# Transformer block on eight cores: keys copied by ScalarE instead of VectorE, and unread TensorE products in the first head, the last head and the second norm

## What was changed

ScalarE, which reads the transposed keys in PSUM for the sums of their squares, now also copies them to SBUF; VectorE did that before. `keep_warm` issues products of the identity with 256 columns of the normed input into a bank whose content nobody reads; `WARM` says how many stand before which steps of the first head and of the last, `WARM_NORM` how many in the second norm. The warm-up of the pipeline moves VectorE's first sums of gate rows (`last.0`) behind the convolutions. The orders of all engines and the use of the banks are rewritten.

```diff
 ORDER = {
     "pe":
...
     "act":
...
     "dve":
-        "Bc.6@3 D.11@1 D.12@1 D.13@1 conv.q.1@0 D.14@1 conv.q.2@0 D.15@1 last.0@0 conv.q.3@0 Ba.7@3 Bc.0@2 "
-        "conv.k.1@0 Ba.1@2 conv.k.2@0 conv.v1.1@1 conv.k.3@0 conv.v1.2@1 last.1@0 conv.v0.1@1 Y@4 X.1.0@1 Bc.1@2 "
-        "conv.v1.3@1 Ba.2@2 conv.v0.2@1 Bc.7@3 S@0 Bc.2@2 R.0@0 R.1@0 Ba.3@2 conv.v0.3@1 M.1.0@1 X.1.1@1 Bc.3@2 "
...
+        "last.0@0 D.11@1 Bc.6@3 D.12@1 D.13@1 Ba.7@3 D.14@1 conv.q.1@0 D.15@1 Bc.0@2 conv.q.2@0 conv.k.1@0 Ba.1@2 "
+        "conv.k.2@0 conv.v1.1@1 conv.k.3@0 conv.q.3@0 last.1@0 conv.v0.1@1 Bc.1@2 Y@4 Ba.2@2 conv.v1.2@1 X.1.0@1 "
+        "conv.v0.2@1 Bc.2@2 S@0 conv.v0.3@1 Ba.3@2 X.1.1@1 conv.v1.3@1 Bc.3@2 M.1.0@1 Ba.4@2 cols@0 Bc.7@3 KK.0@0 "
...
-LATER = {}
+LATER = {("last", 0): ("last", 1)}
...
+WARM = {(HQK - 1, (s, c)): 1 for s in ("Ba", "Bb", "Bc") for c in range(2, NCH)}
+WARM.update({(HQK - 1, ("O",)): 8, (HQK - 1, ("Y",)): 2})
+WARM.update({(0, (s, level, g)): 1 for s in ("X", "M") for level in range(1, LV + 1) for g in range(NG)})
+WARM.update({(0, ("R", 0)): 6, (0, ("KK", 0)): 1, (0, ("P", "v1", 0)): 2, (0, ("X", 1, 0)): 8})
+WARM_NORM = {"residual": 4, "squares": 5, "diagonal": 4, "scaled": 4}
...
+        def keep_warm(count, bank, moving):
+            for _ in range(count):
+                nc.tensor.matmul(bank, ident, moving, start=True, stop=True)
...
+            warm("squares")
...
+            warm("diagonal")
...
                 def step(n, s):
                     kind = s[0]
+                    keep_warm(WARM.get((n, s), 0), (bk1 if n == 0 else ta)[:, 0:OWN], hT[:, 0, 0:OWN])
...
                     elif kind == "R":
 
-                        ps, _ = content(n, s)
+                        ps, done = content(n, s)
                         evicted(act, n - 1, ("S",))
+                        all_of(act, s_sfull, 7, n - 3)
...
                         last.then_inc(s_ksum, 1)
+                        nc.scalar.activation(ktok[n % 3][:, 4 * s[1]:4 * s[1] + 4, :].rearrange("p c d -> p (c d)"),
+                                             ps[:], ACT.Copy).then_inc(done, 1)
...
-                    elif kind == "R":
-
-                        ps, done = content(n, s)
-                        all_of(dve, s_sfull, 7, n - 3)
-                        dve.wait_ge(s_ksum, 2 * n + s[1] + 1)
-                        v.tensor_copy(ktok[n % 3][:, 4 * s[1]:4 * s[1] + 4, :].rearrange("p c d -> p (c d)"),
-                                      ps[:]).then_inc(done, 1)
...
+                def warm(at):
+                    keep_warm(WARM_NORM[at], psB[:, 3, 0:OWN], hT[:, 0, SEQ - OWN:])
+
+                warm("residual")
+                ln_pe(pe, s_ln2, OWN, 1, means, x3, xsq, diag, psA, psB, lambda n: pe.wait_ge(s_x1, KT), warm=warm)
+                warm("scaled")
```

More of the change, by code:

```diff
@@ L77 @@
     "pe":
[4 rows of a table removed]
[4 rows of a table added]
     "act":
[4 rows of a table removed]
[4 rows of a table added]
     "dve":
[6 rows of a table removed]
[5 rows of a table added]
     "pool":
-        "KK.2@2 lower.0@3 lower.1@3 zero.1@2 KK.3@2 zero.0@2 diff.0@1 diff.1@1 X.1.0@2 S@1 X.1.1@2 Bc.6@4 KK.0@1 "
-        "KK.1@1 Bc.7@4",
+        "KK.0@1 KK.1@1 Bc.7@4 KK.2@1 KK.3@1 lower.1@2 lower.0@2 zero.1@1 diff.0@0 zero.0@1 diff.1@0 X.1.0@1 S@0 "
+        "X.1.1@1 Bc.6@3",
     "sp":
-        "N.3@2 NB@2 rows.0@1 rows.1@1 T.0@2 TL.0@2 T.1@2 TL.1@2 wz@3 weights@0 N.1@1 N.0@1 wo@4 N.2@1",
+        "N.3@2 NB@2 rows.0@1 rows.1@1 T.0@2 wz@4 T.1@2 TL.0@2 TL.1@2 weights@0 N.1@1 wo@4 N.0@1 N.2@1",
 }
 BANK_OF = (
-    "P.k.0:0 P.k.1:2 P.q.0:1 P.v0.0:0 P.v0.1:2 P.v1.0:2 P.v1.1:1 S:2 R.0:1 R.1:0 V.0:0 V.1:1 V.2:2 V.3:0 "
-    "KK.0:1 KK.1:2 KK.2:0 KK.3:2 X.1.0:0 X.1.1:1 X.2.0:1 X.2.1:0 X.3.0:2 X.3.1:1 Z:2 O:0 Y:1"
+    "P.k.0:0 P.k.1:2 P.q.0:1 P.v0.0:0 P.v0.1:2 P.v1.0:0 P.v1.1:1 S:1 R.0:2 R.1:2 V.0:1 V.1:0 V.2:0 V.3:0 "
+    "KK.0:1 KK.1:2 KK.2:0 KK.3:2 X.1.0:0 X.1.1:1 X.2.0:1 X.2.1:1 X.3.0:2 X.3.1:2 Z:0 O:0 Y:1"
 )
-LATER = {}
+LATER = {("last", 0): ("last", 1)}
 def key(word):
@@ L184, in layernorm_sems, with ln_pe @@
                     ("mean", "xc", "sq", "var", "ve", "sd", "newton", "diag", "wide", "xn", "h")}
-        def ln_pe(pe, s, blk, nblk, mean_w, src, xc_sq, diag, ps_mean, ps_var, ready, products=None):
+        def keep_warm(count, bank, moving):
+            for _ in range(count):
+                nc.tensor.matmul(bank, ident, moving, start=True, stop=True)
+        def ln_pe(pe, s, blk, nblk, mean_w, src, xc_sq, diag, ps_mean, ps_var, ready, products=None,
+                  warm=lambda at: None):
             for n in range(nblk):
@@ L1543, in _ @@
                 mm = nc.tensor.matmul
-                ln_pe(pe, s_ln2, OWN, 1, means, x3, xsq, diag, psA, psB, lambda n: pe.wait_ge(s_x1, KT))
+                def warm(at):
[3 more added lines that the diff above has]
+                warm("scaled")
                 pe.wait_ge(s_gate, 16)
```

## What the kernel has to compute

```python
h = layernorm(x) * (1 + ca) + sa
q, k, v, z, b, a = split(h @ W_qkvz.T, h @ W_ba.T)       # 16 heads of q, k; 32 of v, z
q, k, v = silu(causal_conv(q, k, v, conv_w))             # four taps
beta = sigmoid(b); g = -exp(A_log) * softplus(a + dt_bias)
q = rmsnorm(q) / HD;  k = rmsnorm(k) / sqrt(HD)
g = cumsum(g, within a chunk)
M = strictly_lower((k * beta) @ k.T * decay)             # for each head and chunk
T = solve_triangular(eye + M, eye)
v_c = T @ (v * beta);  k_cumdecay = T @ (k * beta * exp(g))
for c in chunks:                                         # the recurrence
    v_new = v_c - k_cumdecay @ state
    out   = (q * exp(g)) @ state + attn @ v_new
    state = state * exp(g_last) + (k * exp(g_last - g)).T @ v_new
x = x + ga * ((rmsnorm(out) * norm_w * silu(z)) @ W_out.T)
h = layernorm(x) * (1 + cb) + sb
x = x + gb * (top2_experts(h) + shared_expert(h))
```

## Baseline

| | before |
|---|---|
| time, median of three | 1002.74 us |
| time of the profiled execution | 1000.26 us |
| span of its slowest core | 998.7 us |
| TensorE busy | 849.0 us (85%) |
| VectorE busy | 780.6 us (78%) |
| ScalarE busy | 698.3 us (70%) |
| GpSimd busy | 483.6 us (48%) |
| mean granted TensorE clock of that core | 0.931 |

### Profiler output for the unedited kernel

The page is one execution under the profiler, slowest core; times in us unless marked ns, Lnnn a source line. Parts: engine busy times, 40 slices in busy tenths (PEclk is TensorE's granted clock), DMA queues, the critical chain, the costliest instruction groups (busy, mean ns, idle before and its releaser), DMA issues. The chain is left out here.

```text
span 998.7 us, 30251 instructions; the slowest of 8 cores (982.5 to 998.7 us)
## 1 busy us (share of the span) xinstructions
PE 849.0 (85%) x9168; PEld 655.4 (66%) x9168; DVE 780.6 (78%) x1867; ACT 698.3 (70%) x1722; POOL 483.6 (48%) x434
## 2 busy tenths in 40 slices
PE   6827488989898989898989898989898989777498
PEld 3714466767777667777777777677777776654276
DVE  2445988898989988989999989879989898732231
ACT  2324677797979787978797979777979796642131
POOL 5024655555555555555555656555656563210021
PEclk8556697999999999999999999999999999996699
DMA  6013333342434243434243434233434232100510
GB/s 173 1 48 90 48 93 70 78 89 68 90 68 89 67 88 69 91 68 88 68 80 79 89 69 89 68 70 86 80 78 91 68 68 29 33 23 6 174 63 11
DMA packets 229728, 72.29 MB, mean 72 GB/s; under 512 B 174889, under 2 KB 216873, under 8 KB 229572
## 3 DMA queue, kind: packets, MB, share of 16 engines
q1 hardware_dynamic: 229572, 70.36, 31.2%
HBM read 48.96 MB, written 21.36 MB: 70 GB/s over the span
## 5 line engine op out<-in xcount | busy, mean ns | idle before, releaser
L703 PE MATMUL pp<-hT,wq 128*128 128x512 f32 (+1 forms) x448 | 197.6, 578 | 2.2 <-DVE gb L1219 2.2
L1409 POOL TENSOR_TENSOR gb<-gb,columns 128x1024 f32<-128x1024 f32 x32 | 73.8, 2306 | 155.9 <-DVE last_sum L1179 155.9
L1171 DVE SCALAR_TENSOR_TENSOR vT<-raw_v,cw,vT 128x1024 f32<-128x1024 f32 x96 | 132.1, 1377 | 2.3 <-ACT vT L937 2.1
L703 PEld LDWEIGHTS pp<-hT,wq 128*128 128x128 f32 x448 | 86.1, 196 | 72.0 <-issue 67.5
L761 PE MATMUL pp<-T,N 128*128 128x64 f16 x2304 | 84.9, 194 | 32.0 <-DMA T<-block_inverses 24.2
L761 PEld LDWEIGHTS pp<-T,N 128*128 128x128 f16 x2304 | 78.9, 99 | 37.2 <-issue 36.6
L1420 POOL TENSOR_TENSOR N<-gb,N 128x512 f16<-128x512 f32 x64 | 74.5, 1166 | 47.9 <-ACT N L989 46.9
L1052 ACT ACTIVATE yl<-bk,slc 128x128 f32<-128x128 f32 x224 | 70.8, 374 | 35.8 <-PE bk L834 35.8
L795 PE MATMUL tb<-T_transposed,XI 128*128 128x64 f16 x2304 | 93.8, 193 | 1.1 <-ACT TT L1029 0.8
L814 PE MATMUL bk<-S,kT 128*128 128x256 f32 x224 | 73.8, 412 | 14.0 <-DVE S L1290 11.4
L843 PE MATMUL bk<-yl,ktok 128*128 128x256 f32 x224 | 74.7, 416 | 12.0 <-ACT yl L1052 11.1
(11 more groups left out here) (229 smaller groups left out, 2116.9 us busy)
## 6 DMA issues: line engine op xcount, KB each, us to landing
gb<-gate_rows SPq DMA_DIRECT2D x32, 512.0 KB, 4.8
n_rows<-gb SPq DMA_DIRECT2D x64, 256.0 KB, 2.8
wq<-in_wqkv SPq DMA_DIRECT2D x16, 512.0 KB, 3.3
block_inverses<-WH SPq DMA_DIRECT2D x32, 128.0 KB, 2.0
wz<-in_wz SPq DMA_DIRECT2D x16, 256.0 KB, 3.5
wo<-in_wo SPq DMA_DIRECT2D x16, 256.0 KB, 3.5
NB<-n_rows SPq DMA_DIRECT2D x16, 128.0 KB, 3.2
T<-block_inverses SPq DMA_DIRECT2D x128, 16.0 KB, 3.0
```

The lines of the kernel that those rows point to most:

```text
L703: last = mm(ps[:, 0:at.stop - at.start], wq[n % 2][:, kt, co:co + HD], hT[:, kt, at], start=(kt == 0), stop=(kt == KT - 1))
L1171: v.scalar_tensor_tensor(x, raw[t][:, k:k + x.shape[1]], w, x, ALU.mult, ALU.add).then_inc(s_conv[t], 1)
L1409: g_.tensor_tensor(gb[:, us, :], gb[:, us, :], columns[:, 0, n, us].unsqueeze(2).to_broadcast([P, GU, P]), ALU.subtract).then_inc(s_sub, 1)
```

## Forecast, written ahead of the run

The prediction took near-full VectorE and TensorE to bound the middle and a serial chain at a lowered clock the end. Savings of 10 (middle), 9 (end) and 5 us (start) made 24 us: 979 us, between 965 and 993.

## Measured

Slower: a run takes 3.5% more time than it did.

The kernel takes 1037.95 us (median of 4 runs, 1037.59 to 1039.27) against 1002.98 us before: a ratio of 1.0352, 95% interval 1.0332 to 1.0373. It is 35 us slower, where 24 us less were forecast.

The account below looks back on a forecast made before the run.

Parts of the forecast that it names:

- Two engines are near full, so VectorE's freed time is worth 0.7 us a head, 10 us.: Middle of the run: TensorE and VectorE near full; moving 1.36 us of copies per head saves 10 us over 14 heads.
- The rewritten orders may add to this or take from it; I put them at nothing.: Middle of the run: the new engine orders' effect on the pace of a head was counted as nothing.
- The unread products bring 9 us at the end.: Last head's chain, output product, second norm and router: a higher granted clock saves 5, 1.5 and 2.5 us, 9 in all.
- 5 us at the start.: First head: later gate sums save 2 to 3 us, products holding the clock in 100 to 125 us another 2 to 3.
- The case on the other side: Middle of the run: ScalarE's copy delays squares and evictions, 1.5 us a head, 21 us against 14 won; about 1015 us.

## Looking back

### Why the prediction was wrong

**The main cause.** The change is slower because its rewritten orders lengthen the pace of a head in the middle of the run from 48.9 to 51.5 us: 13 passes of 2.6 us more are 34 us, where the kernel is 35 us slower. (Filling the pipeline also takes 7 us longer, and the end gives 7.5 us back.) The other parts of the change are not the cause: with the copies cut to one column in the changed kernel the pace stayed at 51.4 us, and with the unread products and the later gate sums alone, in the orders of before, it was 49.0 us. The pace is a closed loop: the recurrence over chunks 1 to 7 of one head, whose end releases the projections' evictions of a newer head, behind which the recurrence of the next head stands on ScalarE. In these runs, what was put into a step of this loop came out in the pace. With VectorE's output step moved ahead of the recurrence's fifth chunk in the kernel before, nothing else changed, R (VectorE's part of Ba) of that chunk started 2.26 us later and the loop took 2.36 us more; the kernel was slower by a ratio of 1.036, about as much as by the whole change. The changed kernel has the same placement: the step from chunk 4 to 5 takes 11.1 us instead of 7.9, with R 3.1 us late instead of 0.3, behind key products (1.12 us), two steps of the inverse by levels and that output step (1.52 us). The other pieces of the loop change by -1.5 to +1.7 us each and add up to some -0.4 us. That this placement alone slows the changed kernel is not shown, since undoing it there gave back little (below).

**Two engines are near full, so VectorE's freed time is worth 0.7 us a head, 10 us.** This step failed. Busy shares of 92% on TensorE and VectorE looked like a limit by load; the limit was the serial loop, in which waits and work of others fill the engines between its links. With the copy alone moved to ScalarE, in the orders of before, the pace went from 48.9 to 50.6 us and the kernel was 2.0% slower, because the two copies of 0.61 us stand there ahead of the recurrence's scaling of chunk 2. In the change the copies stand where the loop does not feel them, as the run with the copies cut shows.

**"The rewritten orders may add to this or take from it; I put them at nothing."** This is the step that decided the sign: the orders cost 2.6 us a head. All engines' orders were in the diff, among them the places of the output's first half and of the last key products ahead of the fifth chunk, and the lateness of each link of the recurrence was to be had from the trace of before. The prediction looked at loads and at the ends, and not at what bounds a pass.

**The unread products bring 9 us at the end.** The mechanism was right, the size a little too large. TensorE's granted clock is 1.00 in 925 to 950 us, where the last head's chain runs now, instead of 0.68 in 900 to 925 us before, and a link of that chain (Ba to Bb of chunk 5) takes 1.53 us (949.49 to 951.02) instead of 2.05 (905.95 to 908.00 before). From R of chunk 1 of the last head to the end the change takes 106.0 us instead of 113.5, and so does the kernel of before with the products and the later gate sums alone: 7.5 us. Of these, 3.7 us lie in the chain up to Ba of chunk 7 (29.2 us instead of 32.9), where the prediction counted 5, and 3.8 us behind it, where it counted 4.

**5 us at the start.** With the products and the later gate sums alone the first head's R of chunk 1 came 3.5 us earlier (144.6 us instead of 148.1), but in that profiled run nothing of it was left at the third head's. TensorE's granted clock in 100 to 125 us was 0.66 to 0.82 over the cores there, 0.66 to 0.75 in the change and 0.59 to 0.68 before. In the change VectorE waited 1.06 us for gate rows instead of 4.60, and yet the first head's R of chunk 1 came at 155.1 us. Neither the products (144.6) nor the copy alone (147.7) does that, which leaves the new orders. Both ends together were worth some 8 us (ratio 0.992, 0.987 to 0.997) instead of 14.

**The case on the other side** was named as ScalarE's copies delaying what is behind them by 1.5 us a head. With the copy alone that is what happened, 1.7 us. In the change it was not the cause.

**What stays open.** In these runs putting a step in cost its full delay, and taking it out did not give it back. In the changed kernel, moving the output's halves out of the way gave 0.5 us a head: R of chunk 5 came 1.6 us earlier, but Bb and the scaling of that chunk then started 0.5 us later behind their operands, and S of chunk 6 another 0.5 us later. Moving the key products and the output's first half behind R cost 3.2 us, since TensorE then waited 3 us for the bank that the key products share with a later level product. The trace of the change shows two more late links: Bc of chunk 4 on TensorE (1.47 us behind its operand instead of 0.44) and S of chunk 2 on VectorE (1.21 us instead of 0.11, behind convolution steps). Which of the new places, or of the banks, hold the remaining 2 us was not tested by a run.

### What to carry to other kernels

In a software pipeline with in-order engines, high busy shares do not tell what sets the pace. Follow the carried state through one pass and write down for each link how late it starts behind its operand and on which engine. Then put a known delay into one link and look whether the pass takes it over; that pieces cut end to end add up to a pass proves nothing. Read a changed order as work put into, or taken out of, those links. When an edit moves work off a busy engine, ask first whether it stands in the loop on the new one.

### What the hardware showed

In these runs VectorE's output product, which reads two tensors from SBUF, waited for a GpSimd tensor operation that was already running, however small it was itself. In the change, on core 1, the first product of the pair ahead of R began 0.08 us before GpSimd's subtraction and took 0.35 us; the second began 0.19 us after the subtraction had begun, took 1.25 us and ended 0.15 us after it. With no GpSimd operation beside it the product of 128 x 128 takes 0.34 us; cut to one column, the pair ahead of R still took 1.27 us. In the kernel before the same four instructions had a median of 0.34 to 0.35 us; in the change one of them had a median of 1.25 us, and with the step moved forward in the kernel before two had 1.07 and 1.23 us. So the price of a step depends on its place, and the row of the kernel before does not give it. The Trainium skill, GPSIMD Engine Reference, section 1 (Specifications), says that GpSimd shares its SBUF interfaces with VectorE, with contention for VectorE instructions that have two SBUF inputs; the trace agrees, with the numbers above.
